# Row statistics of the first normalisation moved from VectorE's bn_stats to ScalarE's accumulating activations, in a graph-attention and expert-MLP kernel

## The chip, the cores and the metric

The kernel runs on 1 core of one Trainium2 chip. The metric is the device time of one execution in microseconds (us); lower is better. Times of before come from three runs and one profiled execution.

## What is computed

The input is 6250 nodes of 256 features and 200000 edges. The first step normalises each node's row, and the change touches only that:

```python
def _layernorm(x, axis=-1, eps=1e-05):
    m = jnp.mean(x, axis=axis, keepdims=True)
    v = jnp.var(x, axis=axis, keepdims=True)
    return (x - m) / jnp.sqrt(v + eps)

h = _layernorm(x, axis=-1)
x = x + gnn(h, edges, W_qkv, W_o, ...)      # qkv = h @ W_qkv, softmax over each node's edges, W_o, MLP
x = x + ffn(_layernorm(x, axis=-1), ...)    # shared MLP + the two best of four experts
```

## The kernel before, in words

Three stages follow each other. **build_order** (to about 498 us) sorts the edges on VectorE and, beside it, computes h and the q, k and v rows of every node. **build_attention** gathers k and v rows by the sorted edges and forms the attention sums. **build_dense** does the output projection and the MLPs.

In build_order the edge keys lie as 128 x 2048 values. A bitonic sort network runs on VectorE: `compare` (L192) is one min and one max instruction (L195, L196), and `then` (L183) makes each following instruction wait on a semaphore of its own engine. Steps k = 1 to 11 (L237 to L253) stay inside a partition, in the two halves of `wide`. From k = 12 on each step starts with an exchange: TensorE transposes the keys (`x_to_y`, L341), ScalarE copies the result out of PSUM (`land`, L372), VectorE compares in `order_y`, and TensorE and ScalarE turn them back (`y_to_x`, L349).

The 49 blocks of x (128 rows each; the last has 106) arrive by seven DMAs issued by SyncE (L431, L434) into `big`, called h. After step k = 5, VectorE waits for them and takes 49 `bn_stats` (L250) and 49 `bn_aggr` (L253), which leave mean and variance in `mv`. GpSimd turns these into `rstd` and `shift` by four instructions (L170 to L176). ScalarE, which has written zeros over attT and denT at the very start (L401, L402), waits for that and then normalises and projects block by block: `norm` (L375), TensorE's two transposes (L315), `take_h` (L383), the q matmuls (L326) and their copy (L394), the k and v matmuls (L332) and their copy (L397).

Each engine's order is fixed by the order of the code. `projected_after` (L140) says how many blocks are projected ahead of an exchange: 21 ahead of that of k = 12 (AHEAD), and 4 more after each exchange (EACH). TensorE and ScalarE both run through all 21 before their first instruction of the exchange.

Of the kernel before, what the change touches and what calls it, by code (L numbers as in the profile page):

```python
# [6 lines left out]
F32, BF16, I32 = mybir.dt.float32, mybir.dt.bfloat16, mybir.dt.int32  # L7
ALU, ACT, AX = mybir.AluOpType, mybir.ActivationFunctionType, mybir.AxisListType
# [35 lines left out]
def build_order(nc, S, K, x, src, dst, w_qkv):  # L44
# [10 lines left out]
    P, D, L, T, SL, TOP = S.P, S.D, S.L, S.RT, S.SL, S.BITS  # L55
# [8 lines left out]
    CH = 8  # L64
# [3 lines left out]
    with ExitStack() as ctx:  # L68
        def sb(name, shape, dt):
            return ctx.enter_context(nc.sbuf_tensor(f"order_{name}", shape, dt))  # L70
# [4 lines left out]
        def sem(name):  # L75
            return K.stack.enter_context(nc.semaphore(f"order_{name}"))
# [20 lines left out]

        w_sb = sb("w_qkv", [P, 2, 3 * D], F32)
        h = K.big[:].rearrange("p (t n) -> p t n", n=D)
        stats = sb("stats", [P, S.BLK, 6], F32)  # L100
        mv = sb("mv", [P, S.BLK, 2], F32)
        rstd = sb("rstd", [P, S.BLK], F32)
        shift = sb("shift", [P, S.BLK], F32)
        minus_half = sb("minus_half", [P, S.BLK], F32)
# [10 lines left out]
        src_in, dst_in, w_in, x_in = sem("src_in"), sem("dst_in"), sem("w_in"), sem("x_in")  # L115
# [2 lines left out]
        turned, landed = sem("turned"), sem("landed")  # L118
        slots, slots_out = sem("slots"), sem("slots_out")
        row_nodes, none_out = K.row_nodes, K.none_out  # L120
        measured, scaled = sem("measured"), sem("scaled")
        normed, hT_turned, hT_ok = sem("normed"), sem("hT_turned"), sem("hT_ok")
        q_ready, kv_ready, q_taken, kv_taken = sem("q_ready"), sem("kv_ready"), sem("q_taken"), sem("kv_taken")
        h_stored, zeros_out = sem("h_stored"), sem("zeros_out")
# [12 lines left out]
        def rows_of(t):  # L137
            return P if t < S.BLK - 1 else S.TAIL
# [5 lines left out]
        @block.gpsimd  # L144
        def _(pool):
            nc.gpsimd.memset(src_i[:, S.EC - 1:S.EC], S.LOW).then_inc(filled, 1)
            nc.gpsimd.memset(dst_i[:, S.EC - 1:S.EC], S.LOW).then_inc(filled, 1)
            nc.gpsimd.memset(zeros[:], 0.0).then_inc(zeroed, 1)
            nc.gpsimd.iota(part[:], pattern=[[0, 1]], base=P, channel_multiplier=1).then_inc(const, 1)
            nc.gpsimd.iota(node_key[:], pattern=[[P, S.BLK]], base=0, channel_multiplier=1).then_inc(const, 1)  # L150
            nc.gpsimd.memset(no_node[:], 0.0).then_inc(const, 1)
            pool.wait_ge(const, 3)
            nc.gpsimd.affine_select(out=no_node[:], in_=no_node[:], compare_op=ALU.is_gt, fill=S.LAST_KEY, base=S.V,
                                    pattern=[[-P, S.BLK]], channel_multiplier=-1).then_inc(const, 1)
            nc.gpsimd.memset(none[:], -1.0).then_inc(const, 1)
            nc.gpsimd.memset(h[:, S.BLK - 1, :], 0.0).then_inc(filled, 1)
            nc.gpsimd.memset(minus_half[:], -0.5).then_inc(ident_ok, 1)
            nc.gpsimd.iota(K.iota_i[:], pattern=[[1, P]], base=0, channel_multiplier=0).then_inc(ident_ok, 1)
            nc.gpsimd.memset(K.ident[:], 0.0).then_inc(ident_ok, 1)
            nc.gpsimd.memset(K.spreader[:], 0.0).then_inc(ident_ok, 1)  # L160
            pool.wait_ge(ident_ok, 4)
            nc.gpsimd.affine_select(out=K.ident[:], in_=K.ident[:], compare_op=ALU.not_equal, fill=1.0, base=0,
                                    pattern=[[-1, P]], channel_multiplier=1).then_inc(ident_ok, 1)
            nc.gpsimd.tensor_copy(K.iota_f[:], K.iota_i[:]).then_inc(ident_ok, 1)
            spread = K.spreader[:].rearrange("h (a b) -> h a b", b=S.HD)
            nc.gpsimd.affine_select(out=spread, in_=spread, compare_op=ALU.not_equal, fill=1.0, base=0,
                                    pattern=[[-1, S.H], [0, S.HD]], channel_multiplier=1).then_inc(ident_ok, 1)
            pool.wait_ge(ident_ok, 7)
            pool.wait_ge(measured, S.BLK)
            nc.gpsimd.tensor_single_scalar(rstd[:], mv[:, :, 1], 1e-5, ALU.add).then_inc(scaled, 1)  # L170
            pool.wait_ge(scaled, 1)
            nc.gpsimd.tensor_tensor(rstd[:], rstd[:], minus_half[:], ALU.pow).then_inc(scaled, 1)
            pool.wait_ge(scaled, 2)
            nc.gpsimd.tensor_tensor(shift[:], rstd[:], mv[:, :, 0], ALU.mult).then_inc(scaled, 1)
            pool.wait_ge(scaled, 3)
            nc.gpsimd.tensor_single_scalar(shift[:], shift[:], -1.0, ALU.mult).then_inc(scaled, 1)  # L176
            pool.wait_ge(scaled, 4)

        @block.vector
        def _(dve):  # L180
            n = [0]

            def then(ins):  # L183
                n[0] += 1
                ins.then_inc(step, 1)
                dve.wait_ge(step, n[0])
# [50 lines left out]
            for k in range(1, FREE + 1):  # L237
                for j in reversed(range(k)):
                    compare(xs[now], xs[1 - now], x_bit(j), 0, L)
                    now = 1 - now  # L240
                if k < FREE - 1:
                    scale_where_differ(xs[now], x_bit(k), x_bit(k + 1))
                elif k == FREE - 1:
                    low, high = sides(xs[now], x_bit(k), 0, L)
                    scale(low, even)
                    then(scale(high, odd))
                if k == 5:
                    dve.wait_ge(x_in, 16 * ((S.BLK - 1) // CH + 1))
                    for t in range(S.BLK):
                        last = nc.vector.bn_stats(stats[:, t, :], h[:, t, :])  # L250
                    then(last)
                    for t in range(S.BLK):
                        nc.vector.bn_aggr(mv[:, t, :], stats[:, t, :]).then_inc(measured, 1)  # L253
            assert now == 0
            for a in range(2):
                half = xs[0][:, a * HALF:(a + 1) * HALF]
# [108 lines left out]
        @block.scalar  # L365
        def _(act):
            at = [0]

            def land(out, a, b):
                at[0] += 1  # L370
                act.wait_ge(turned, at[0])
                nc.scalar.activation(out, turn_ps[a][b][:], ACT.Copy).then_inc(landed, 1)  # L372

            def norm(t):
                nc.scalar.activation(h[:, t, :], h[:, t, :], ACT.Identity, bias=shift[:, t:t + 1],  # L375
                                     scale=rstd[:, t:t + 1]).then_inc(normed, 1)

            def take_h(t):
                n = rows_of(t)
                act.wait_ge(hT_turned, t + 1)  # L380
                if t >= 2:
                    act.wait_ge(kv_ready, t - 1)
                nc.scalar.activation(hT[:, t % 2, :, 0:n], hT_ps[:, :, 0:n], ACT.Copy).then_inc(hT_ok, 1)  # L383

            def project(t):
                n, b = rows_of(t), t % SB
                if t + 1 < S.BLK:
                    take_h(t + 1)
                if t + 2 < S.BLK:
                    norm(t + 2)  # L390
                act.wait_ge(q_ready, t + 1)
                if t >= SB:
                    act.wait_ge(stored[b], 32 * (t // SB))
                nc.scalar.activation(qkv[0:n, b, 0:D], q_ps[0:n, :], ACT.Copy,  # L394
                                     scale=float(S.HD) ** -0.5).then_inc(q_taken, 1)
                act.wait_ge(kv_ready, t + 1)
                nc.scalar.activation(qkv[0:n, b, D:3 * D], kv_ps[0:n, :], ACT.Copy).then_inc(kv_taken, 1)  # L397

            act.wait_ge(zeroed, 1)
            nothing = zeros[:, 0:1].unsqueeze(2)  # L400
            nc.scalar.activation(K.attT[:], nothing.to_broadcast([P, 2, S.V + P]), ACT.Copy).then_inc(later, 1)  # L401
            nc.scalar.activation(K.denT[:], zeros[0:S.H, 0:1].to_broadcast([S.H, S.V + P]), ACT.Copy).then_inc(later, 1)  # L402
            act.wait_ge(scaled, 4)
            act.wait_ge(measured, S.BLK)
            norm(0)
            norm(1)
            take_h(0)
            for t in range(projected_after(FREE)):
                project(t)
            for k in range(FREE + 1, TOP + 1):  # L410
                y = ys[0][:].rearrange("p (h b l c) -> p h b l c", h=2, b=2, l=4)
                x_ = xs[0][:].rearrange("p (h b c l) -> p h b l c", h=2, b=2, l=4)
                for v in (y, x_):
                    for a in range(2):
                        for b in range(2):
                            land(v[:, a, b], a, b)
                for t in range(projected_after(k - 1), projected_after(k)):
                    project(t)
            act.wait_ge(later, 2)
# [1216 lines left out]
```

## Time and profile before

| what | us |
|---|---|
| median of three runs (3735.98 to 3739.15) | 3737.69 |
| the profiled execution, its whole time | 3738.99 |
| its span, first to last instruction | 3737.2 |
| VectorE busy over the span | 3200.1 (86%) |
| TensorE busy (matmul) | 2821.7 (76%) |
| ScalarE busy | 2039.6 (55%) |
| GpSimd busy | 1890.0 (51%) |

Times in rows count from the span's start. A row of the groups view gives line, engine, operation, tiles, shapes, the count, the busy time, the mean length of one, and the idle time of the engine just before them with what ended it. L12 is line 12 of the kernel.

### The profile page before, as it was taken

What the parts mean: (1) busy time and instruction counts of PE and PEld (TensorE: products, weight loads), DVE (VectorE), ACT (ScalarE), POOL (GpSimd) and SP (SyncE); (2) the same over time, 40 slices, a digit from 0 to 9 for tenths busy, and PEclk for the clock granted to TensorE, in tenths of its full rate; (3) what the DMA queues carried; (4) which work ended last, traced back from release to release, by engine and by line L of the source; (5) the groups of instructions that cost most, each with busy time, mean ns of one, the idle gap of its engine ahead of it and who ended that gap; (6) DMA issues with size and microseconds to landing.
All of it is one profiled execution on the core that took longest, in us unless ns stands there. A gap on an engine that the chain in (4) does not pass through costs nothing. (4 is left out here: it accounts for less than half of the span.)

```text
span 3737.2 us, 71525 instructions
## 1 busy us (share of the span) xinstructions
PE 2821.7 (76%) x15113; PEld 2217.4 (59%) x15113; DVE 3200.1 (86%) x6530; ACT 2039.6 (55%) x8381; POOL 1890.0 (51%) x1920
## 2 busy tenths in 40 slices
PE   0545447777777777877777777777877799999998
PEld 0444335555555555655655555555656588888887
DVE  9999979989989899889999999899998577777775
ACT  2333236667666666666666666666766233333333
POOL 1000047777777777777777777777776000000000
PEclk9866669989999899899899899899898799999999
DMA  3211156666767666666676666667665100000000
GB/s 101 106 46 45 45 162 197 195 195 197 195 195 196 195 194 196 194 194 197 195 196 196 196 196 195 195 195 197 195 195 180 38 26 25 24 22 23 24 24 17
DMA packets 315324, 523.29 MB, mean 140 GB/s; under 512 B 97969, under 2 KB 192290, under 8 KB 314934
## 3 DMA queue, kind: packets, MB, share of 16 engines
q0 software_dynamic: 144800, 409.84, 38.5%
q1 hardware_dynamic: 170262, 111.13, 10.3%
q14 instruction: 242, 1.98, 0.2%
q8 instruction: 20, 0.33, 0.0%
HBM read 551.96 MB, written 33.57 MB: 157 GB/s over the span
## 5 line engine op out<-in xcount | busy, mean ns | idle before, releaser
L676 POOL DMA_INDIRECT big<-kv_rows,att_idx x1810 | 1818.5, 1005 | 977.0 <-issue 525.7
L817 PE MATMUL att_sums_ps<-att_onehot,att_ev 128*128 128x128 f32 x7240 | 1107.0, 306 | 0.5
L817 PEld LDWEIGHTS att_sums_ps<-att_onehot,att_ev 128*128 128x128 f32 x7240 | 969.9, 211 | 41.6 <-issue 11.3
L904 ACT ACTIVATE att_ev<-big,att_e_act 128x32 f32<-128x32 f32 x2896 | 655.6, 308 | 35.7 <-PE att_sums_ps L820 20.9
L762 DVE TENSOR_TENSOR att_prod<-big,att_q_ps 128x1280 f32<-128x1280 f32 x362 | 534.3, 1476 | 46.6 <-DMA big<-kv_rows,att_idx 40.2
L768 DVE TENSOR_REDUCE att_raw<-att_prod 128x40 f32<-128x1280 f32 x362 | 537.7, 1485 | 0.0
L732 DVE TENSOR_TENSOR att_ev<-big,att_e_ps 128x512 f32<-128x512 f32 x724 | 488.2, 674 | 12.4 <-issue 10.9
L1187 POOL TENSOR_TENSOR mlp_rstd<-mlp_var,mlp_minus_half 125x2 f32<-125x2 f32 x75 | 51.9, 693 | 747.9 <-DVE mlp_var L1230 747.9
L873 PE MATMUL att_max_ps<-ident,att_rowmax 128*16 128x128 f32 x362 | 107.3, 296 | 379.6 <-DVE att_rowmax L781 379.4
L873 PEld LDWEIGHTS att_max_ps<-ident,att_rowmax 128*16 128x16 f32 x362 | 33.8, 93 | 510.4 <-issue 489.5
L838 PE MATMUL att_q_ps<-att_q,att_hotT 128*128 128x256 f32 x724 | 289.7, 486 | 3.2 <-DMA att_q<-q_rows 3.2
L847 PE MATMUL att_hot_ps<-att_fade,att_half_spread 16*128 16x2 f32 x724 | 138.5, 258 | 175.8 <-ACT att_hotT L913 141.0
L847 PEld LDWEIGHTS att_hot_ps<-att_fade,att_half_spread 16*128 16x128 f32 x724 | 119.8, 205 | 196.7 <-issue 135.7
L933 ACT ACTIVATE attT<-attT,att_new_att,att_fadeT x724 | 234.7, 370 | 0.0
L963 ACT ACTIVATE att_fade<-att_half_mask,att_drop 16x2 f32<-16x2 f32 x362 | 106.6, 294 | 181.7 <-DVE att_drop L797 180.9
L791 DVE TENSOR_TENSOR_SCAN att_upto<-att_flags,att_upto,att_max_ps 16x128 f32<-16x128 f32 x362 | 169.4, 468 | 36.1 <-PE att_max_ps L873 34.9
L1406 PE MATMUL mlp_mm_ps<-mlp_preT,wide 128*128 128x250 f32 x800 | 188.2, 396 | 3.5 <-ACT mlp_preT L1524 0.7
L195 DVE TENSOR_TENSOR wide<-wide 128x512 f32<-128x512 f32 (+1 forms) x197 | 175.2, 889 | 8.6 <-DVE wide L199 1.3
L838 PEld LDWEIGHTS att_q_ps<-att_q,att_hotT 128*128 128x128 f32 x724 | 122.7, 213 | 97.0 <-issue 90.9
L1418 PE MATMUL mlp_yb_ps<-wide,big 128*125 128x256 f32 x800 | 176.8, 379 | 0.8 <-ACT big L1531 0.8
L942 ACT ACTIVATE att_fadeT<-att_hot_ps 128x2 f32<-128x2 f32 x362 | 62.4, 172 | 207.6 <-PE att_hot_ps L847 207.6
L196 DVE TENSOR_TENSOR wide<-wide 128x512 f32<-128x512 f32 (+1 forms) x197 | 173.9, 883 | 0.0
(194 smaller groups left out, 4698.1 us busy)
## 6 DMA issues: line engine op xcount, KB each, us to landing
att_q<-q_rows SPq DMA_DIRECT2D x362, 128.0 KB, 3.4
big<-kv_rows,att_idx POOLq DMA_INDIRECT x1810
kv_rows<-order_qkv SPq DMA_DIRECT2D x48, 256.0 KB, 2.0
big<-h_rows SPq DMA_DIRECT2D x25, 250.0 KB
big<-in_x_dram SPq DMA_DIRECT2D x25, 250.0 KB
out_dram<-mlp_res SPq DMA_DIRECT2D x25, 250.0 KB
big<-in_x_dram SPq DMA_DIRECT2D x6, 1024.0 KB
q_rows<-order_qkv SPq DMA_DIRECT2D x48, 128.0 KB, 1.7
```

Source lines behind the costliest of these rows:

```text
L195: nc.vector.tensor_tensor(b0, a0, a1, ALU.min)
L676: pool.indirect_dma_start(out=kv[b][:, j, :], out_offset=None, in_=K.kv_dram, in_offset=bass.IndirectOffsetOnAxis(ap=idx[:, u, j:j + 1], a ...
L732: nc.vector.tensor_tensor(ev[u % 2][:, slots].rearrange("p s (h c) -> p s h c", h=H), kv[b][:, slots, D:2 * D].rearrange("p s (h c) -> p s ...
L762: nc.vector.tensor_tensor(prod[:], kv[b][:, :, 0:D], q_ps[u % 2][:].unsqueeze(1).to_broadcast([P, SL, D]), ALU.mult).then_inc(multiplied, 1)
L768: nc.vector.tensor_reduce(raw[:].rearrange("p s h -> p (s h)"), prod[:].rearrange("p s (h c) -> p (s h) c", h=H), AX.X, ALU.add)\
L817: nc.tensor.matmul(att_ps[u % 2][:, k, :], ev[u % 2][:, j, k * P:(k + 1) * P], onehot[:, u, :], start=j == 0, stop=j == SL - 1)
L838: nc.tensor.matmul(q_ps[u % 2][:], hotT[:], q[u][:], start=True, stop=True).then_inc(expanded, 1)
L847: nc.tensor.matmul(fade_ps, half_spread[:], fade[:, b, :], start=True, stop=True).then_inc(spread, 1)
L904: last = nc.scalar.activation(ev[u % 2][:, j, h * S.HD:(h + 1) * S.HD], kv[b][:, j, D + h * S.HD:D + (h + 1) * S.HD], ACT.Copy, scale=e_ac ...
L933: nc.scalar.activation(K.attT[:, k, bass.ds(n0, 1)], K.attT[:, k, bass.ds(n0, 1)], ACT.Identity, bias=new_att[:, k:k + 1], scale=fadeT[:, ...
L1406: last = nc.tensor.matmul(mm_ps[m % 2][:, i, 0:N], w_i[:, k, c * P:(c + 1) * P], preT[:, k, :], start=k == 0, stop=k == 1)
L1418: last = nc.tensor.matmul(yb_ps[:, j, :], inter[:, c, j * TN:(j + 1) * TN], w_2[:, c, :], start=c == 0, stop=c == FC - 1)
```

## The change

VectorE loses its 98 statistics instructions. ScalarE gets 98 others, ahead of its zeroing of attT and denT: as soon as x is there, 49 copies of a block into `scrap` that also sum it (`accum_out`), one small copy that makes minus the mean (`centre`), and 49 squares of (x + centre) that also sum. At most two of them are in flight, by waits on `summed`. GpSimd computes rstd from the sum of squares and shift as rstd times centre, with three instructions in place of four. Nothing else is changed.

```diff
-        stats = sb("stats", [P, S.BLK, 6], F32)
-        mv = sb("mv", [P, S.BLK, 2], F32)
+        mean = sb("mean", [P, S.BLK], F32)
+        centre = sb("centre", [P, S.BLK], F32)
+        square_sum = sb("square_sum", [P, S.BLK], F32)
+        scrap = sb("scrap", [P, 2, D], F32)
...
-            pool.wait_ge(measured, S.BLK)
-            nc.gpsimd.tensor_single_scalar(rstd[:], mv[:, :, 1], 1e-5, ALU.add).then_inc(scaled, 1)
+            pool.wait_ge(measured, 2)
+            nc.gpsimd.tensor_scalar(rstd[:], square_sum[:], 1.0 / D, 1e-5, ALU.mult, ALU.add).then_inc(scaled, 1)
...
-            nc.gpsimd.tensor_tensor(shift[:], rstd[:], mv[:, :, 0], ALU.mult).then_inc(scaled, 1)
-            pool.wait_ge(scaled, 3)
-            nc.gpsimd.tensor_single_scalar(shift[:], shift[:], -1.0, ALU.mult).then_inc(scaled, 1)
-            pool.wait_ge(scaled, 4)
+            nc.gpsimd.tensor_tensor(shift[:], rstd[:], centre[:], ALU.mult).then_inc(scaled, 1)
...
-                if k == 5:
-                    dve.wait_ge(x_in, 16 * ((S.BLK - 1) // CH + 1))
-                    for t in range(S.BLK):
-                        last = nc.vector.bn_stats(stats[:, t, :], h[:, t, :])
-                    then(last)
-                    for t in range(S.BLK):
-                        nc.vector.bn_aggr(mv[:, t, :], stats[:, t, :]).then_inc(measured, 1)
...
+            act.wait_ge(x_in, 16 * ((S.BLK - 1) // CH + 1))
+            for t in range(S.BLK):
+                if t >= 2:
+                    act.wait_ge(summed, t - 1)
+                nc.scalar.activation(scrap[:, t % 2, :], h[:, t, :], ACT.Copy, accum_out=mean[:, t:t + 1])\
+                    .then_inc(summed, 1)
+            act.wait_ge(summed, S.BLK)
+            nc.scalar.activation(centre[:], mean[:], ACT.Copy, scale=-1.0 / D).then_inc(measured, 1)
+            act.wait_ge(measured, 1)
+            for t in range(S.BLK):
+                act.wait_ge(summed, S.BLK + t - 1)
+                nc.scalar.activation(scrap[:, t % 2, :], h[:, t, :], ACT.Square, bias=centre[:, t:t + 1],
+                                     accum_out=square_sum[:, t:t + 1]).then_inc(summed, 1)
+            act.wait_ge(summed, 2 * S.BLK)
+            act.sem_inc(measured, 1)
             act.wait_ge(zeroed, 1)
...
-            act.wait_ge(scaled, 4)
-            act.wait_ge(measured, S.BLK)
+            act.wait_ge(scaled, 3)
```

ScalarE's order from its first instruction to the first block's norm (L375 before, L367 in the change), before:

```order
L401 ACT_TABLE_LOAD
L401 ACTIVATE attT<-order_zeros 128x12756 [waits order_zeroed]
L402 ACTIVATE denT<-order_zeros 8x6378
L375 ACTIVATE big<-big,order_shift,order_rstd 128x256 [waits order_measured,order_scaled]
L375 ACTIVATE big<-big,order_shift,order_rstd 128x256
```

and with the change:

```order
L395 ACT_TABLE_LOAD
L395 ACTIVATE order_scrap,order_mean<-big 128x256 [waits order_x_in]
L395 ACTIVATE order_scrap,order_mean<-big 128x256
L395 ACTIVATE order_scrap,order_mean<-big 128x256 [waits order_summed] x47
L398 ACTIVATE order_centre<-order_mean 128x49 [waits order_summed]
L402 ACTIVATE order_scrap,order_square_sum<-big,order_centre 128x256 [waits order_summed,order_measured]
L402 ACTIVATE order_scrap,order_square_sum<-big,order_centre 128x256 [waits order_summed] x48
L408 ACTIVATE attT<-order_zeros 128x12756 [waits order_summed,order_zeroed]
L409 ACTIVATE denT<-order_zeros 8x6378
L367 ACTIVATE big<-big,order_shift,order_rstd 128x256 [waits order_scaled]
```

The two zeroing instructions moved behind the wait for x and behind 99 new instructions.

VectorE's order between step k = 5 and step k = 6 of the sort, before:

```order
L199 TENSOR_SCALAR wide<-wide 128x32x16
L250 BN_STATS order_stats<-big 128x6 [waits order_x_in,order_step]
L250 BN_STATS order_stats<-big 128x6 x48
L253 BN_AGGR order_mv<-order_stats 128x2 [waits order_step]
L253 BN_AGGR order_mv<-order_stats 128x2 x48
L195 TENSOR_TENSOR wide<-wide 128x64x16
```

and with the change:

```order
L198 TENSOR_SCALAR wide<-wide 128x32x16
L194 TENSOR_TENSOR wide<-wide 128x64x16 [waits order_step]
```

The sort's instructions follow each other directly; VectorE no longer waits for x.

## Rows read from the trace of the kernel before

**Rows 1.** Busy time of each engine by stretch (us, busy us with counts, granted clock, DMA).
```profile
51.00:72.00 21.00, 0.00 (x0) 0.00 (x0) 20.93 (x101) 0.00 (x0) 0.80 (x1) 1.00 0.00 0
72.00:225.00 153.00, 82.06 (x384) 70.44 (x384) 148.23 (x150) 49.01 (x111) 10.93 (x4) 0.81 0.24 85
225.00:500.00 275.00, 123.14 (x526) 103.09 (x526) 262.69 (x395) 77.77 (x142) 0.00 (x0) 0.65 0.14 50
```

**Rows 2.** Timeline, VectorE's and GpSimd's statistics (start, length, engine, line, operation).
```profile
50.75 0.76 DVE L199 TENSOR_SCALAR wide<-wide 128x512 f32<-128x512 f32 x2
51.55 16.10 DVE L250 BATCH_NORM_STATS2 order_stats<-big 128x6 f32<-128x256 f32 x49
67.69 3.33 DVE L253 BATCH_NORM_AGGREGATE order_mv<-order_stats 128x2 f32<-128x6 f32 x49
70.94 1.19 DVE L195 TENSOR_TENSOR wide<-wide 128x1024 f32<-128x1024 f32 x1
71.20 1.15 POOL L170 TENSOR_SCALAR order_rstd<-order_mv 128x49 f32<-128x49 f32 x1 [67.19 <-DVE order_mv L253]
...
72.44 8.93 POOL L172 TENSOR_TENSOR order_rstd<-order_rstd,order_minus_half 128x49 f32<-128x49 f32 x1
```

**Rows 3.** Timeline, the end of the 21 projections and the first exchange.
```profile
83.22 1.09 ACT L375 ACTIVATE big<-big,order_shift,order_rstd 128x256 f32<-128x256 f32 x2 [64.90 <-POOL order_shift L176]
...
146.66 0.60 ACT L397 ACTIVATE order_qkv<-order_kv_ps 128x512 f32<-128x512 f32 x1 [1.18 <-PE order_kv_ps L332]
...
198.60 3.69 PE L341 MATMUL order_turn_ps<-ident,wide 128*128 128x128 f32 x16 [51.98 <-DVE wide L199]
199.77 0.60 ACT L372 ACTIVATE order_y<-order_turn_ps 128x512 f32<-128x512 f32 x1 [52.51 <-PE order_turn_ps L341]
...
201.25 0.69 DVE L195 TENSOR_TENSOR order_y<-order_y 128x512 f32<-128x512 f32 x1 [2.04 <-ACT order_y L372]
```

**Rows 4.** DMA traffic as x arrives (busy by stretch), and the issue of the next transfer, the weights.
```profile
25.00:26.00 1.00, 0.00 (x0) 0.00 (x0) 0.97 (x2) 0.00 (x0) 0.00 (x0) 1.00 1.11 375
...
27.00:28.00 1.00, 0.00 (x0) 0.00 (x0) 0.97 (x3) 0.00 (x0) 0.00 (x0) 1.00 0.90 297
28.00:29.00 1.00, 0.00 (x0) 0.00 (x0) 0.97 (x3) 0.00 (x0) 0.00 (x0) 1.00 0.28 99
...
L435 SPq DMA_DIRECT2D order_w_qkv<-in_L_gnn_W_qkv_dram x1: 2064/2064/2064, 20.2 to 20.2; - x1
...
DMA to landing us min/median/max: 10.5/10.5/10.5
```

**Rows 5.** Groups of ScalarE's instructions up to 650 us, each shape apart.
```profile
L375 ACT ACTIVATE big<-big,order_shift,order_rstd 128x256 f32<-128x256 f32 x49 | 29.3, 599 | 64.9 <-POOL order_shift L176 64.9
...
L383 ACT ACTIVATE order_hT<-order_hT_ps 128x256 f32<-128x256 f32 x48 | 18.6, 387 | 1.2 <-PE order_hT_ps L315 1.2
...
L401 ACT ACTIVATE attT<-order_zeros 128x12756 f32<-128x12756 f32 x1 | 10.8, 10834 | 0.0
...
L963 ACT ACTIVATE att_fade<-att_half_mask,att_drop 16x2 f32<-16x2 f32 x20 | 5.9, 295 | 15.8 <-DVE att_drop L797 15.7
...
L402 ACT ACTIVATE denT<-order_zeros 8x6378 f32<-8x6378 f32 x1 | 5.5, 5500 | 0.0
...
L927 ACT ACTIVATE att_new_att<-att_sums_ps 128x2 f32<-128x2 f32 x17 | 2.9, 172 | 8.0 <-issue 8.0
```

**Rows 6.** Timeline, the end of a later batch of four projections, the exchange behind it.
```profile
221.97 0.60 ACT L397 ACTIVATE order_qkv<-order_kv_ps 128x512 f32<-128x512 f32 x1 [1.18 <-PE order_kv_ps L332]
...
231.30 1.98 PE L341 MATMUL order_turn_ps<-ident,wide 128*128 128x128 f32 x8 [9.37 <-DVEq L282]
```

**Rows 7.** Timeline, the end of the sort and the first gather of the attention stage.
```profile
478.82 0.60 ACT L397 ACTIVATE order_qkv<-order_kv_ps 106x512 f32<-106x512 f32 x1 [1.42 <-PE order_kv_ps L332]
...
491.11 1.23 DVE L290 TENSOR_SCALAR wide<-order_y 128x2048 int32<-128x2048 int32 x1
...
492.36 0.36 SPq L456 DMA_DIRECT2D slot_table<-wide  x1
...
500.36 1.27 POOL L676 DMA_INDIRECT big<-kv_rows,att_idx  x1 [417.18 <-DMA att_idx<-slot_table]
```

More of the change, by code:

```diff
@@ L120, in build_order @@
         row_nodes, none_out = K.row_nodes, K.none_out
-        measured, scaled = sem("measured"), sem("scaled")
+        summed, measured, scaled = sem("summed"), sem("measured"), sem("scaled")
         normed, hT_turned, hT_ok = sem("normed"), sem("hT_turned"), sem("hT_ok")
```

## The prediction

> **What bounds the kernel now.** I read three views, in this order. The busy time by stretch says which engine fills the sort stage: from 72 to 225 us VectorE is busy 148.2 of 153.0 us and ScalarE 49.0, from 225 to 500 us VectorE 262.7 of 275.0 [rows 1]. The timeline then shows what the statistics cost in that stage: step 5's last scaling, 49 bn_stats in 16.10 us, 49 bn_aggr in 3.33 us, and the next compare, one behind the other without a gap [rows 2]. Last, I looked for anything other than VectorE that could hold the stage's end. The last projection's copy starts at 478.82 us, while VectorE only begins to take the slots out of the sorted keys at 491.11; the table is stored from 492.36, and GpSimd, idle for 417.18 us, begins its first gather at 500.36 once that table is read back [rows 7]. So the stage ends by VectorE's chain, and the projections end 11.7 us before it (478.82 + 0.60 against 491.11). Whatever VectorE gains ahead of that point, the two later stages start earlier by as much: they hold no wait for an absolute time, only for this stage's tables.
>
> **Part 1, VectorE.** The statistics go from 51.55 to 70.94 us, where the next compare starts [rows 2]: 16.10 + 3.33, with the small gaps in them 70.94 - 51.55 = **19.4 us** less on the chain. The waits that remain in the sort are the ones that were there. VectorE's wait for x disappears too, but x had long landed (below), so that is worth nothing.
>
> **Part 2, GpSimd.** Three instructions in place of four. The chain before ran from 71.20 to about 83.22, where the first norm starts [rows 2, 3]: 12.0 us, most of it the power (8.93). It now begins when the squares end, while ScalarE zeroes attT and denT for 10.83 + 5.50 = 16.3 us [rows 5]. So it lies beside the zeroing with at least 4.3 us to spare and costs nothing; without that cover it would delay the first norm by up to 12 us.
>
> **Part 3, ScalarE.** This is where the change could take its gain back. Before, the zeroing lay in time that nobody wanted (ScalarE idled 64.90 us ahead of the first norm [rows 3]). Now it waits for x, then comes a run of 98 passes, then the zeroing, then the first norm.
>
> x's landing: the transfers run at 297 GB/s in 27 to 28 us and fall to 99 in 28 to 29, and the weights, queued behind x, land at 20.2 + 10.5 = 30.7 us [rows 4]. I take 28.0; it can't be before 25 or so nor after 30.7.
>
> One pass has no row with an accumulator. Its parts do:
> - A plain copy with no pointer operand: the two zeroings differ by 6378 elements and 5.33 us, so 0.836 ns per element and 0.166 us fixed; 256 elements make 0.380 us. The nearest real one is 0.387 [rows 5].
> - The square has one pointer operand (centre). The form with two, the norm, is 0.599 [rows 5]; half-way between gives 0.490.
> - Writing the sum out: the nearest row is an instruction that moves two values per partition, 0.172 [rows 5]. I take it in full, as if it stood behind each pass, because the zeroing and norm rows only show passes that have no such tail.
>
> So 49 x (0.380 + 0.172) + 49 x (0.490 + 0.172) = 27.0 + 32.4 = 59.5 us, 0.607 per pass. Centre, a copy of 49 elements, is 0.2 with 0.3 for its two waits, together 0.5. The first norm starts at 28.0 + 59.5 + 0.5 + 16.3 = **104.3 us**, 21 us later than before (83.22).
>
> Bounds on a pass. From below: no tail at all, and neighbours overlapping as the first two norms do (two in 1.09 where twice 0.599 would be 1.20, so 0.11 each [rows 3, 5]): 0.435 - 0.11 = 0.325, norm at 28.0 + 31.9 + 16.8 = 76.7. From above: the dearest form, 0.599, with a tail as long as the smallest two-pointer instruction, 0.295 [rows 5], nothing overlapped: 0.894, norm at 132.4. I take 0.607, since both named parts are rows of nearly the same operation; the ends are kept.
>
> Does the late norm reach VectorE? TensorE and ScalarE must finish 21 projections before the first exchange. From the first norm's start to TensorE's last matmul of them took 198.60 - 51.98 - 83.22 = 63.4 us [rows 3]. VectorE now asks for the exchange at 198.60 - 19.4 = 179.2. TensorE would be free at 104.3 + 63.4 = 167.7: **11.5 us in hand** of the 52.0 before. ScalarE is free 0.6 us later and is wanted 1.2 us later [rows 3], so TensorE sets it. Full gain holds while the norm starts before 115.8, that is while a pass costs less than (115.8 - 28.0 - 16.8) / 98 = **0.724 us**. Above that each 0.01 us of a pass costs 0.98 us, once: the later batches of four keep their own place behind each exchange, with 9.4 us of idle TensorE in front of the next [rows 6]. As all of them shift with VectorE, none comes nearer to it.
>
> Here a rule speaks against the change. The rows alone say: 19.4 us on one engine become 59.5 on another, and only 11.5 us of slack are left. The Trainium skill, "ScalarE: Activation LUTs", Rules for kernel authors, advises VectorE rather than ScalarE for adds, multiplies and the like, since VectorE is faster per element. By that rule the edit is a loss of 59.5 - 19.4 = 40.1 us of engine time; the rows agree that the work is dearer there, but it reaches the kernel's time only past the slack, which is rival B, and its chance stands there.
>
> **Sum.** -19.4 (VectorE), 0 (GpSimd, hidden), 0 (ScalarE, hidden by 11.5). Against the profiled execution: 3738.99 - 19.4 = 3719.6 us. The median of the runs shown lies 1.3 us lower, which gives 3718.3. I say **3719.0**, between the two.
>
> **The rivals.** Differences under 0.2%, 7.5 us, are what a measurement of this kernel can't tell from none.
>
> A. *ScalarE is a little late.* A pass costs 0.724 to 0.846 us, the first exchange waits for TensorE, and 0 to 11.9 of the 19.4 us are given back. For it: the accumulator's price is the one that no row shows, and 0.599 + 0.172 would already be 0.771, a delay of 4.6 us: 3719.0 + 4.6 = 3723.6. Against it: the copies have no pointer and the squares only one. Chance 0.14, most of it at the near end.
>
> B. *The accumulating passes run one at a time and make it slower.* Each pass waits on `summed` for the one two before it. If the sum's write-out has to finish before the next pass begins, the tail and the wait are exposed each time: the upper end 0.894 plus 0.11 of overlap lost to the wait makes 1.004 us, norm at 28.0 + 98.4 + 16.8 = 143.2, exchange possible at 206.6 where VectorE asks at 179.2. That is 27.4 us late, 8.0 more than was gained: 3739.0 + 8.0 = 3747.0. It decides from 0.922 per pass on (norm at 135.2). For it: every second instruction here waits on its own engine. Against: VectorE's sort does that at every compare, and its chain of 1.1 to 1.2 us instructions shows next to no gap (the scaling ends at 51.51, its successor starts at 51.55 [rows 2]). Chance of a result slower by over 7.5 us 0.07; of one within 7.5 either way (0.846 to 1.0) 0.09.
>
> C. *The gain is lost downstream.* The attention stage of 2400 us could meet another phase of TensorE's clock (granted 0.65 in 225 to 500 us, 0.81 in 72 to 225 [rows 1]) or of its gathers and run some us longer or shorter. The shift is a pure one, so I give this 0.03 for more than 8 us; a spread of 2 to 3 us is in the range. Its time would be 3730 or so.
>
> D. *A little more than 19.4.* TensorE now pauses 11.5 us ahead of the first exchange instead of 52. Its 16 transposes took 3.69 us [rows 3], 0.23 each, and if it were faster there up to 1 us could come on top. But after a pause of 9.4 us eight took 1.98, 0.25 each [rows 6], so I expect nothing. It only lowers the range's end.
>
> **How the numbers follow.** Full gain 0.67, A 0.14, B and what lies short of it 0.16, C 0.03. Faster by over 0.2%: 0.67 + 0.14 and a share of C's, 0.83; within 0.2%: 0.10; slower: 0.07. The range: down from 3718.3 by half the spread of the runs (3.2 us, half is 1.6), 1 for D and 1.7 for C, 3714.0; up to 3731.0, which takes in A's whole stretch (3719.6 + 11.9 = 3731.5, nearly) and leaves out B and the upper bound's 0.894 (late by 16.6, 3736).
>
> **What would show each step.** VectorE's stretch between step 5 and step 6 has no gap and every later row of the sort is 19.4 us earlier: first exchange at 179.2, slots at 471.7, first gather at 481.0. ScalarE's passes take about 0.55 and 0.66 us from start to start; zeroing begins near 88, the first norm near 104. GpSimd's chain ends before the zeroing does. TensorE idles about 11.5 us ahead of the first exchange. The forecast is wrong if that idle time is nil and VectorE waits for the copy into `order_y` by more than the 2.04 us of before [rows 3]; if passes are above 0.724 us; or if the sort ends 19.4 us earlier and the whole doesn't.

## The result, and the profile after

The changed kernel takes **3706.1 us** (median of four runs, 3705.6 to 3709.3) against 3738.4 for the kernel before beside it (3736.0 to 3739.2): ratio 0.9915, 95% interval 0.990 to 0.993. It is 32.3 us faster, where 19.4 were forecast, and lies 8 us below the stated range. The profiled execution has a span of 3704.1 us, 33.1 less than before.

The sort stage came out as forecast. Timeline of the changed kernel, as in [rows 2], [rows 3] and [rows 7] (start, length, engine, line):

```profile
88.87 1.08 ACT L367 ACTIVATE big<-big,order_shift,order_rstd 128x256 f32<-128x256 f32 x2
...
179.11 3.69 PE L333 MATMUL order_turn_ps<-ident,wide 128*128 128x128 f32 x16 [27.51 <-DVE wide L198]
...
471.48 1.23 DVE L282 TENSOR_SCALAR wide<-order_y 128x2048 int32<-128x2048 int32 x1
...
480.74 1.29 POOL L682 DMA_INDIRECT big<-kv_rows,att_idx  x1 [397.21 <-DMA att_idx<-slot_table]
```

The first exchange is at 179.11 instead of 198.60, the slots at 471.48 instead of 491.11, the first gather at 480.74 instead of 500.36. So the stage gives 19.6 us, and TensorE has 27.5 us in hand ahead of the exchange, more than the 11.5 forecast.

The other 13.5 us came where nothing was edited. The one-line view of the gathers, of before and then of the changed kernel (minimum, median and maximum length in ns, first and last start in us):

```profile
L676 POOL DMA_INDIRECT big<-kv_rows,att_idx x1810: 992/998/1270, 500.4 to 2879.4; - x181
```

```profile
L682 POOL DMA_INDIRECT big<-kv_rows,att_idx x1810: 992/998/1295, 480.7 to 2849.2; - x181
```

From first to last gather the attention stage takes 2379.0 us before and 2368.5 after: **10.5 us less**. From there to the dense stage's first GpSimd instruction it is 22.7 against 20.8 (1.8 less), and the dense stage is 835.1 against 834.1 (1.0 less). 19.6 + 10.5 + 1.8 + 1.0 = 32.9, the whole difference of the spans but for rounding.

What is different in that stage shows in the list of waits, from 520 to 2860 us, before:

```profile
ACT att_hotT L913 <- issue: 123.2, 43, 3.5
```

and in the changed kernel:

```profile
ACT att_hotT L919 <- issue: 8.7, 43, 0.2
```

The last two numbers are the times it happened and the longest. The stage is a loop of 44 rounds of eight tiles, entered once from above and 43 times by a branch back. `att_hotT` is the first thing that ScalarE does in a round, and "issue" means that it waited for nothing that the profile shows. Before, it stood still for 2.9 us (123.2 / 43) at the head of each of the 43 rounds that follow a branch back, and for nothing at the head of the first; after, for 0.2. The DMA view of the same stretch, before and after (packets, MB, share of 16 engines), points to the reason: before, the queue that carries instructions moved 1.82 MB in it, after next to nothing. The 215 packets between the two are five for each branch back.

```profile
q14 instruction: 222, 1.82, 0.3%
```

```profile
q14 instruction: 7, 0.06, 0.0%
```

One such pause, in the timeline of before, and TensorE waiting behind it:

```profile
1040.71 0.28 ACT L913 ACTIVATE att_hotT<-att_hot_ps 128x128 f32<-128x128 f32 x1 [2.94 <-issue]
```

```profile
1041.12 0.37 PE L847 MATMUL att_hot_ps<-att_fade,att_half_spread 16*128 16x2 f32 x2 [3.27 <-ACT att_hotT L913]
```

The hypothesis: at each branch back, ScalarE had to fetch instructions of its loop anew. In the built programs the loop is 310 instructions of ScalarE, and ahead of it the change adds 100 (98 passes, the copy for `centre`, one semaphore increment). The trace shows 98 accumulator reads besides, one behind each pass, which makes 198. The loop itself is not changed, so it lies at another place in the engine's stream of instructions. The Trainium skill, "Runtime: NRT & Kernel Launch", Instruction fetch mechanics, says that most engines hold two blocks of 256 instructions and that a taken branch to a block outside these two forces a fetch before anything goes on. By that a loop of 310 instructions fits when it starts in the first 203 places of a block and touches a third block when it starts in the last 53. Moved by 198, it passes out of the bad case from any of the 53 places; moved by 256, it stays in it.

### The profile page after: what moved, and what is told of

Read it like the earlier page. It is cut to its first block and busy times, and to the rows that moved or that the text cites. A ratio compares the mean times of both kernels' runs of the same rounds, so it can differ in the third digit from the quotient of the medians.

```text
span 3704.1 us, 71622 instructions
## 1 busy us (share of the span) xinstructions
PE 2842.5 (77%) x15113; PEld 2244.1 (61%) x15113; DVE 3193.2 (86%) x6432; ACT 2085.1 (56%) x8578; POOL 1881.1 (51%) x1919
## 3 DMA queue, kind: packets, MB, share of 16 engines
q1 hardware_dynamic: 170262, 111.13, 10.5%
## 5 line engine op out<-in xcount | busy, mean ns | idle before, releaser
L682 POOL DMA_INDIRECT big<-kv_rows,att_idx x1810 | 1810.8, 1000 | 954.1 <-issue 543.8
L823 PE MATMUL att_sums_ps<-att_onehot,att_ev 128*128 128x128 f32 x7240 | 1138.9, 312 | 3.0 <-ACT denT L941 0.5
L823 PEld LDWEIGHTS att_sums_ps<-att_onehot,att_ev 128*128 128x128 f32 x7240 | 998.0, 216 | 44.0 <-issue 17.5
L844 PE MATMUL att_q_ps<-att_q,att_hotT 128*128 128x256 f32 x724 | 282.2, 475 | 4.1 <-DMA att_q<-q_rows 3.6
L853 PEld LDWEIGHTS att_hot_ps<-att_fade,att_half_spread 16*128 16x128 f32 x724 | 127.7, 217 | 78.3 <-ACT att_fade L969 44.1
```

The lines of the kernel that those rows point to most:

```text
L682: pool.indirect_dma_start(out=kv[b][:, j, :], out_offset=None, in_=K.kv_dram, in_offset=bass.IndirectOffsetOnAxis(ap=idx[:, u, j:j + 1], a ...
L823: nc.tensor.matmul(att_ps[u % 2][:, k, :], ev[u % 2][:, j, k * P:(k + 1) * P], onehot[:, u, :], start=j == 0, stop=j == SL - 1)
L844: nc.tensor.matmul(q_ps[u % 2][:], hotT[:], q[u][:], start=True, stop=True).then_inc(expanded, 1)
L853: nc.tensor.matmul(fade_ps, half_spread[:], fade[:, b, :], start=True, stop=True).then_inc(spread, 1)
```

## The experiments

**Position alone, kernel before (e1, e2, e3).** ScalarE gets n semaphore increments while it idles ahead of the first norm; the semaphore is used nowhere else. n is 54, 198 or 256.

```diff
             nc.scalar.activation(K.denT[:], zeros[0:S.H, 0:1].to_broadcast([S.H, S.V + P]), ACT.Copy).then_inc(later, 1)
+            for _ in range(n):
+                act.sem_inc(pad, 1)
```

Expected of n = 54:

> The kernel before, with 54 semaphore increments added to ScalarE's code while it idles ahead of the first norm. Nothing else moves. Theory F: the 2.9 us pause of ScalarE once per round of the attention loop (43 rounds, 123.2 us in all) comes from where the 310 instructions of its loop lie in the engine's instruction memory; with blocks of 256 instructions a loop of 310 lies in three blocks only when it starts in the last 53 places of one, and 54 more instructions take it out of there from any of them. So the pause falls to 0.2 us a round (8.7 us in all), the instruction queue carries next to nothing in the attention stage instead of 1.83 MB, gathers take 2368 us from first to last instead of 2379, and the time is about 12 to 14 us less: 3725. Rival R: the attention stage got shorter because it began 19.6 us earlier or because ScalarE did other work before it; then this run equals the kernel before, 3738, with the pause still there.

Expected of n = 198:

> The kernel before, with 198 semaphore increments, as many instructions as the change puts ahead of ScalarE's attention loop (98 passes, 98 accumulator reads, one copy, one increment). Theory F: the loop lies where it lies in the changed kernel; 3725, pause of 0.2 us a round. Rival R: 3738. If the position matters but blocks of 256 do not, this one is fast and the run with 54 may be slow.

Expected of n = 256:

> The kernel before, with 256 semaphore increments: the same place in a block as in the kernel before, one block on. Theory F with blocks of 256 instructions: the pause of 2.9 us is back in all 43 rounds and the time is 3738. If blocks have another size, or if any added instruction helps, 3725.

**The change with the old position (e4).** The same insertion with n = 58 in the changed kernel, at the same place behind the zeroing.

> The changed kernel, with 58 semaphore increments behind its zeroing of attT and denT: 198 + 58 = 256, so ScalarE's attention loop lies at the same place in a block as in the kernel before. Theory F: the pause of 2.9 us a round comes back, the sort stage keeps its 19.6 us, and the time is 3706 + 13 = 3719, which is the 19.4 us alone that was predicted. The 58 increments take a few us of ScalarE, of 27.5 in hand, and cost nothing. Rival R: 3706, as the attention stage begins as early as in the changed kernel.

The kernel before, measured beside all four, was 3739.5 us.

| kernel | us | ratio, 95% interval | ScalarE's pause at the loop's head, 43 rounds | first to last gather |
|---|---|---|---|---|
| e1, before + 54 | 3725.5 | 0.9963 (0.9949 to 0.9976) | 8.0 | 2368.8 |
| e2, before + 198 | 3724.9 | 0.9962 (0.9948 to 0.9975) | 8.7 | 2367.4 |
| e3, before + 256 | 3740.6 | 0.9998 (0.9989 to 1.0007) | 123.1 | 2377.3 |
| e4, change + 58 | 3720.8 | 0.9948 (0.9934 to 0.9961) | 121.8 | 2380.0 |

The wait rows behind the column, of e1, e3 and e4 in this order:

```profile
ACT att_hotT L916 <- issue: 8.0, 43, 0.2
```

```profile
ACT att_hotT L916 <- issue: 123.1, 43, 3.5
```

```profile
ACT att_hotT L922 <- issue: 121.8, 43, 3.6
```

Fifty-four increments that do nothing make the kernel before 14 us faster; 256 leave it as it was. With 198, the change's own number, the kernel before is as fast as with 54 (e2), without any of the change in it. 58 in the changed kernel bring the pause back and cost 14.7 us (3720.8 against 3706.1; 13.6 if the 1.1 us between the two kernels before, 3739.5 and 3738.4, is taken off), though its attention stage still begins at 480.9 us, as early as in the changed kernel. So the earlier start (rival R) is not the reason, and "any added instruction helps" isn't either. The position is, with a period that 256 fits; a divisor of 256, such as 128, would fit these runs too. That the 98 reads count as instructions is borne out by e4: by the 100 of the built program alone its loop would have moved by 158, and by the rule above to a place without the pause. The instruction queue follows each time: 8 packets in e1 and e2, 222 in e3 and e4. In e4 what is left of the change is its statistics alone, 3739.5 - 3720.8 = **18.7 us** (by the interval 15 to 25), where 19.4 were forecast.

Why 123 us of pause cost only 10 to 11, as the traces suggest it: GpSimd sets this stage's pace with a gather every 1.30 us, five to a tile, and the value buffers hold four tiles. Through the pause of 1037.8 to 1040.7 it keeps that pace in the trace of before:

```profile
1038.83 1.00 POOL L676 DMA_INDIRECT big<-kv_rows,att_idx  x1 [0.30 <-issue]
1040.13 1.00 POOL L676 DMA_INDIRECT big<-kv_rows,att_idx  x1 [0.31 <-issue]
```

What gets through is in the groups view. Before, the 1810 gathers are busy 1818.5 us with 559.8 of idle before them but for the first; in the changed kernel (row below; 397.2 of its 954.1 us of idle is the wait for the first) 1810.8 and 556.9. So 7.7 us are gathers that took longer and 2.9 are waits.

```profile
L682 POOL DMA_INDIRECT big<-kv_rows,att_idx x1810 | 1810.8, 1000 | 954.1 <-issue 543.8
```

The longer gathers lie behind the pauses. By GpSimd's timeline 95 gathers of before take over 1.05 us, 35 in the changed kernel, and nearly all of the extra length falls 9 to 36 us after the end of a pause, while the other engines catch up. With the pause brought or kept there by padding it is the same: 98 such gathers in e4 and 89 in e3, 29 in e1. What in the catching up lengthens them was not settled.

**The slack (e5).** attT is zeroed four times more, one after the other, ahead of the zeroing that stood there.

```diff
+            for _ in range(4):
+                nc.scalar.activation(K.attT[:], nothing.to_broadcast([P, 2, S.V + P]), ACT.Copy).then_inc(rezeroed, 1)
+                act.wait_ge(rezeroed, _ + 1)
             nc.scalar.activation(K.attT[:], nothing.to_broadcast([P, 2, S.V + P]), ACT.Copy).then_inc(later, 1)
```

> The changed kernel, with attT zeroed four more times by ScalarE ahead of the first norm (4 x 10.9 = 43.5 us, four instructions more, too few to move the attention loop out of its place). Slack theory: the first norm moves from 88.9 to 132.4 us, TensorE ends its 21 projections 63.4 later, at 195.8, and VectorE asks for the exchange at 179.1, so the first exchange is 16.7 us late and everything behind it too: 3706.1 + 16.7 = 3722.8. If later stages or the projections take the delay up, 3706; if the whole 43.5 came through, 3749.6.

It took 3721.1 us, 15.0 more than the change. In its timeline the norm starts at 132.61, TensorE goes from the last projection into the exchange without a pause at 195.36, and VectorE waits 17.56 us:

```profile
132.61 1.07 ACT L368 ACTIVATE big<-big,order_shift,order_rstd 128x256 f32<-128x256 f32 x2
...
195.36 2.07 PE L334 MATMUL order_turn_ps<-ident,wide 128*128 128x128 f32 x16
...
197.16 0.69 DVE L195 TENSOR_TENSOR order_y<-order_y 128x512 f32<-128x512 f32 x1 [17.56 <-ACT order_y L365]
```

From norm to exchange it is 62.8 us where 63.4 was used, and the exchange is 16.3 us late (195.36 against 179.11). VectorE's first compare behind it is only 15.4 late, against this row of the changed kernel:

```profile
181.76 0.69 DVE L194 TENSOR_TENSOR order_y<-order_y 128x512 f32<-128x512 f32 x1 [2.04 <-ACT order_y L364]
```

The 0.85 us between is TensorE. Busy without a gap, it has a granted clock of 1.00 from 179 to 195.3 us (the 2.4 GHz level) and does the 16 transposes in 2.07 us. In the changed kernel, after a pause of 27.5 us, they take 3.69, at 0.53 in 179 to 183 us (near the 1.2 GHz level). That is rival D of the prediction, met here only where TensorE runs up to the exchange. The first gather is 496.5 - 480.7 = 15.8 us late where 16.7 was expected. The four instructions more leave the loop where it has no pause: ScalarE's waits at its head are 8.7 us, as in the changed kernel.

**One pass in flight (e6).** Each pass waits for the one before it instead of the one two before.

```diff
-                if t >= 2:
-                    act.wait_ge(summed, t - 1)
+                if t >= 1:
+                    act.wait_ge(summed, t)
...
-                act.wait_ge(summed, S.BLK + t - 1)
+                act.wait_ge(summed, S.BLK + t)
```

> The changed kernel, with every statistics pass of ScalarE waiting for the one before it, not for the one two before: what rival B of the prediction supposed. In the changed kernel a copy pass takes 0.40 us from start to start and a square 0.49. If an exposed wait costs 0.1 to 0.3 us, the passes take 53 to 73 us instead of 43.6, the first norm starts at 99 to 118 us against a limit of 115.7, and the time is 3706 to 3709. Rival B's price of 1.0 us a pass would put the norm at 143 and the time at 3733 or more.

It took 3705.9 us, the same as the change. Its first passes, and the changed kernel's first passes, in the timelines:

```profile
28.26 0.42 ACT L395 ACTIVATE order_scrap<-big 128x256 f32<-128x256 f32 x1 [26.19 <-DMA big<-in_x_dram]
28.59 0.19 ACT L395 ACTIVATION_READ_ACCUMULATOR order_scrap<-big 128x1 f32 x1
28.80 0.42 ACT L395 ACTIVATE order_scrap<-big 128x256 f32<-128x256 f32 x1
```

```profile
28.42 0.42 ACT L395 ACTIVATE order_scrap<-big 128x256 f32<-128x256 f32 x1 [26.34 <-DMA big<-in_x_dram]
28.74 0.18 ACT L395 ACTIVATION_READ_ACCUMULATOR order_scrap<-big 128x1 f32 x1
28.83 0.40 ACT L395 ACTIVATE order_scrap<-big 128x256 f32<-128x256 f32 x1
```

With one in flight a copy pass is 0.54 us from start to start (28.26 to 28.80), with two 0.40 (28.83 to 29.23 for the next). The squares go at 0.63 and 0.49. The 13.4 us that this adds come off TensorE's reserve, 14.1 instead of 27.5 ahead of the exchange, and nothing of them reaches the end.

## Why the prediction was wrong

- **VectorE, 19.4 us off the chain: right.** 19.6 at the first gather, 18.7 in the time when the rest of the effect is taken out (e4).
- **GpSimd's chain hidden: right.** It began at 72.82 us and its last instruction at 83.12; the zeroing ran from 72.72 to 88.96.
- **ScalarE's passes: right in kind, mis-sized.** 0.607 us a pass was forecast, from a pass and a full tail behind it. The reads are there, 0.186 us each against 0.172 taken, but a read overlaps both neighbours, so a pass costs 0.40 as copy and 0.50 as square, 0.449 in the mean ((48.12 - 28.42 + 72.72 - 48.40) / 98). The main parts, forecast at 0.380 and 0.490, were right within 0.02; the term that was mis-sized is the tail of 0.172, taken in full. The first norm came at 88.9, not 104.3, and the reserve was 27.5, not 11.5. The lower bound, 0.325, and the upper, 0.894, held it.
- **The slack rule (63.4 us for 21 projections, delay passed on once): right.** e5 gave 15.0 to 15.8 us where it says 16.7; D takes off 0.85.
- **The step that failed: "Whatever VectorE gains ahead of that point, the two later stages start earlier by as much", and in rival C "The shift is a pure one".** The two later stages did start earlier by as much, but they were not the same afterwards. The prediction's only doubt of this step was a chance of 0.03 for more than 8 us, put down to clock or gathers; the difference is 13.5 us, and its cause is another. What went unread is in the trace of before: 123.2 us of ScalarE idle at one line of the attention loop, 43 times, with no engine named as releaser, and 1.8 MB on the instruction queue. The sum held only the instructions that the change moves on ScalarE, not what they displace. By the rule of the Trainium skill given above, 198 instructions more ahead of a loop of 310 can move that loop into or out of the pause; this case's traces agree with it (123.2 against 8.7 us, and e1 to e4). It would have been a rival of either sign: a kernel that has the pause can only lose it, so here minus 10 to 15 us.
- **The rule against the edit.** The sum of 40.1 us of engine time rests on the mis-sized passes. The 98 passes took 44.0 us on ScalarE against 19.4 on VectorE, so the work is dearer by 24.6, and all of it lay in the reserve.
- **Rival A, B: not met.** A pass was far under 0.724, and B's exposed wait, made on purpose in e6, costs 0.14 us a pass, not enough.

Left open: at which place in a block the loop starts, since only distances were tested; whether the period is 256 or a divisor of it, as far as the runs alone go; and how the pause of 2.9 us divides into fetch and wait. About 3 us of the 14 lie behind the last gather or in the spread of the runs.

## What to carry to other kernels

Before an edit is priced, look in the waits for an engine that stands at the head of a loop for "issue", once a round, and at the traffic of the instruction queue. If both are there, as here, the loop may be lying where it has to be fetched again, and an edit ahead of it on that engine can remove the pause or bring it back; 54 increments that do nothing removed it here. When two versions differ in the number of instructions ahead of such a loop, compare them with the old position restored by padding (here 58), or the edit is credited with what its length did.

Work that is taken off the engine at the bound is worth its full time only while the receiving engine's reserve lasts; here that reserve was one subtraction from the timeline, and zeroing attT four times more, until the reserve was used up, confirmed it.

## What the runs showed of the hardware

A loop of 310 ScalarE instructions pauses 2.9 us at each branch back in one position and 0.2 in another, and a shift of 256 instructions changes nothing. An accumulator output adds a read of 0.186 us on ScalarE that lies almost wholly beside its neighbours: 0.40 us per 128x256 copy pass with two in flight, 0.54 with one.
